# Graph attention on one core: a group's visit with itself computes ten of its sixteen blocks

### Which function is being tuned?

```python
Hn = (H - mean) * rsqrt(var + BN_EPS) * gamma + beta
Hx = Hn @ Wt + bt
e = sigmoid(Hx @ Hx.T)
Am = where(ceil(A * 0.01) > 0, e, -9e15); Am[diagonal] = 1.0
Aw = softmax(Am, axis=1)
out1 = leaky_relu(Hn @ W1 + b1)
out2 = leaky_relu(Aw @ (Hn @ W2 + b2))
x = layernorm(x + concatenate([out1, out2], axis=-1))
```

### What does the change do?

A self visit computes only the ten blocks on and above its diagonal, as two units of 640 columns: blocks (0; 0,1,2,3) and (3; 3), then (1; 1,2,3) and (2; 2,3). The six blocks above the diagonal now also go through mask_j, transpose_p, the copy and product_j, like those of a pair. Its ring slot is released only when mask_j is done too. At the start, the first group's Hx is projected ahead of the bias matmuls, which write to a score bank now.

```diff
+    OWN = (((0, (0, 1, 2, 3)), (3, (3,))), ((1, (1, 2, 3)), (2, (2, 3))))
+    OWN_ABOVE = tuple([(b, c) for b, cs in part for c in cs if c > b] for part in OWN)
+    def pieces(u):
+        gi, gj, t = groups(u)
+        if gi != gj:
+            return tuple((2 * t + h, tuple(range(GB)), h * GW) for h in range(2))
+        (b0, cs0), (b1, cs1) = OWN[t]
+        return (b0, cs0, 0), (b1, cs1, len(cs0) * P)
+    def blocks_of(u):
+        return [(b, c) for b, cs, _ in pieces(u) for c in cs]
+    def width(u):
+        return P * len(blocks_of(u))
+    def turned(u):
+        return (GW, GW) if is_pair(u // UT) else (2 * P, P)
...
@@ sync: loads of the ring
                     sp.wait_ge(adjt_ready, UT * (v - RING) + UT)
+                    if not is_pair(v - RING):
+                        sp.wait_ge(masked_j, UT * (v - RING) + UT)
...
@@ scalar: tanh, expo, copy_out
+                    nc.scalar.activation(f_b[:, u % NF, c:c + w], sc[(2 * u + h) % NSC][:, 0:w], ACT.Tanh,
...
-                for h in range(2):
-                    act.wait_ge(pt_ready, 2 * o + h + 1)
+                for h, w in enumerate(turned(u)):
+                    act.wait_ge(pt_ready, 2 * u + h + 1)
...
+                    nc.scalar.copy(p_t[:, u % 2, c:c + w], pt_ps[h][:, 0:w]).then_inc(pt_copied, 1)
...
-                if is_off(k - 1):
+                if k:
                     copy_out(k - 1)
...
@@ vector: split, mask_i, mask_j
-                f = f_b[:, u % NF, :]
+                f = f_b[:, u % NF, 0:width(u)]
...
+                stt(out=p_i[:, u % 2, 0:w], in0=adj_t[:, 0:w], scalar=0.0, in1=f_b[:, u % NF, 0:w],
                     op0=ALU.is_gt, op1=ALU.mult).then_inc(masked_i, 1)
...
+                for b, cs, f in pieces(u):
+                    w = len(cs) * P - P
+                    if w:
+                        m = stt(out=p_j[:, u % 2, c:c + w], in0=slot[:, 0, b, GW - w:GW], scalar=0.0,
+                                in1=f_b[:, u % NF, f + P:f + P + w], op0=ALU.is_gt, op1=ALU.mult)
+                    c += w
+                m.then_inc(masked_j, 1)
...
-                if is_off(k):
                     mask_j(k)
...
@@ tensor: start
-            pe.wait_ge(bn_step, 8)
+            pe.wait_ge(bn_step, 4)
             pe.wait_ge(xt_copied, NG)
-            mm(acc_i[:, 0:2 * DH], bn_bb[:, :], w12[:, :], start=True, stop=True)
-            mm(acc_i[:, 2 * DH:2 * DH + 1], wt[:, :], bn_b, start=True, stop=True).then_inc(bias_ready, 1)
...
                 mm(hx_bank[i][:, :], wt_a[:, :], xt[:, i * GW:(i + 1) * GW], start=True, stop=True
                    ).then_inc(hx_ready, 1)
                 if i == 0:
-                    pe.wait_ge(bn_step, 10)
+                    pe.wait_ge(bn_step, 8)
+                    mm(sc[2][:, 0:2 * DH], bn_bb[:, :], w12[:, :], start=True, stop=True)
+                    mm(sc[2][:, 2 * DH:2 * DH + 1], wt[:, :], bn_b, start=True, stop=True).then_inc(bias_ready, 1)
...
@@ tensor: scores, transposes, products
+                    mm(o, j_hi, hx[:, hi + i:hi + GW], start=True, stop=False)
+                    mm(o, j_hi, hx[:, lo + i:lo + GW], start=False, stop=False)
                     if gi == gj:
+                        mm(o[:, 0:P], ident_bf[:, :], big_bf[:, :], start=False, stop=False, skip_group_check=True)
+                    mm(o, j_lo, hx[:, hi + i:hi + GW], start=False, stop=True).then_inc(scores_ready, 1)
...
+                for n, (b, c) in enumerate(blocks_of(u)):
+                    m = nc.tensor.transpose(adj_t[:, n * P:(n + 1) * P], upper[:, c, b * P:(b + 1) * P], ident_bf[:, :])
...
+                for n, (b, c) in enumerate(blocks_of(u)):
+                    m = weigh(acc, c, p_i[:, u % 2, n * P:(n + 1) * P], gj * GB + b, fresh and n == 0)
...
+                for h, w in enumerate(turned(u)):
+                    if u:
+                        pe.wait_ge(pt_copied, 2 * u - 1 + h)
+                    for b in range(w // P):
+                        m = nc.tensor.transpose(pt_ps[h][:, b * P:(b + 1) * P], p_j[:, u % 2, c:c + P], ident_f[:, :])
...
+                for n, (b, c) in enumerate(blocks_of(u) if pair else OWN_ABOVE[t]):
+                    m = weigh(acc, b, p_t[:, u % 2, n * P:(n + 1) * P], gi * GB + c, pair and t == 0 and n == 0)
...
-                if is_off(k - 1):
+                if k:
                     transpose_p(k - 1)
...
-                if is_off(k - 1):
+                if k:
                     product_j(k - 1)
```

More of the change, by code:

```diff
@@ L64, in groups, with is_pair @@
         return *VISITS[u // UT], u % UT
[L66 to L71, removed]
+    def is_pair(v):
+        return VISITS[v][0] != VISITS[v][1]
+    OWN = (((0, (0, 1, 2, 3)), (3, (3,))), ((1, (1, 2, 3)), (2, (2, 3))))
[12 more added lines that the diff above has]
+        return (GW, GW) if is_pair(u // UT) else (2 * P, P)
     ROW_END = {UT * v + UT - 1: i for v, (i, j) in enumerate(VISITS) if i != j and j == NG - 1}
@@ L184, in loads_of @@
         def loads_of(v, h):
-            return sum(w % RING == v % RING and (h == 0 or is_off(UT * w)) for w in range(v + 1))
+            return sum(w % RING == v % RING and (h == 0 or is_pair(w)) for w in range(v + 1))
         flush_no = {}
@@ L211, in _ @@
                     continue
-                if v >= RING and OFF[UT * (v - RING + 1)]:
-                    sp.wait_ge(masked_j, OFF[UT * (v - RING + 1)])
+                if v >= RING:
+                    sp.wait_ge(masked_j, UT * (v - RING) + UT)
                 sp.dma_start(ring[:, s, 1, :, :], adj_rows[:, gj * GB:(gj + 1) * GB, gi * GW:(gi + 1) * GW]
@@ L346, in tanh @@
             def tanh(u):
-                for h in range(2):
+                for h, (_, cs, c) in enumerate(pieces(u)):
+                    w = len(cs) * P
                     act.wait_ge(scores_ready, 2 * u + h + 1)
[L349 to L354, removed]
+                    if u >= NF:
+                        act.wait_ge(masked_j, u - NF + 1)
+                    nc.scalar.activation(f_b[:, u % NF, c:c + w], sc[(2 * u + h) % NSC][:, 0:w], ACT.Tanh,
                                          scale=0.5 / (HS * HS)).then_inc(tanh_done, 1)
@@ L358, in expo @@
                 act.wait_ge(tanh_done, 2 * u + 2)
-                nc.scalar.activation(f_b[:, u % NF, :], f_b[:, u % NF, :], ACT.Exp, scale=0.5, bias=exp_bias
+                nc.scalar.activation(f_b[:, u % NF, 0:width(u)], f_b[:, u % NF, 0:width(u)], ACT.Exp, scale=0.5, bias=exp_bias
                                      ).then_inc(exp_done, 1)
             def copy_out(u):
-                o = OFF[u]
-                for h in range(2):
-                    act.wait_ge(pt_ready, 2 * o + h + 1)
-                    if o >= 2:
-                        act.wait_ge(prod_j_done, o - 1)
-                    nc.scalar.copy(p_t[:, o % 2, h * GW:(h + 1) * GW], pt_ps[h][:, :]).then_inc(pt_copied, 1)
+                c = 0
+                for h, w in enumerate(turned(u)):
+                    act.wait_ge(pt_ready, 2 * u + h + 1)
+                    if u >= 2:
+                        act.wait_ge(prod_j_done, u - 1)
+                    nc.scalar.copy(p_t[:, u % 2, c:c + w], pt_ps[h][:, 0:w]).then_inc(pt_copied, 1)
+                    c += w
             for i in range(NG):
@@ L407, in _ @@
             dve.wait_ge(bias_ready, 1)
-            nc.vector.tensor_scalar(bts, acc_i[:, 2 * DH:2 * DH + 1], btc, HS, ALU.add, ALU.mult).then_inc(bn_step, 1)
-            tt(b12[:, :], acc_i[:, 0:2 * DH], b12[:, :], ALU.add).then_inc(bn_step, 1)
+            nc.vector.tensor_scalar(bts, sc[2][:, 2 * DH:2 * DH + 1], btc, HS, ALU.add, ALU.mult).then_inc(bn_step, 1)
+            tt(b12[:, :], sc[2][:, 0:2 * DH], b12[:, :], ALU.add).then_inc(bn_step, 1)
             dve.wait_ge(bn_step, 10)
@@ L447, in mask_i @@
                     dve.wait_ge(prod_i_done, u - 1)
-                stt(out=p_i[:, u % 2, :], in0=adj_t[:, :], scalar=0.0, in1=f_b[:, u % NF, :],
+                w = width(u)
+                stt(out=p_i[:, u % 2, 0:w], in0=adj_t[:, 0:w], scalar=0.0, in1=f_b[:, u % NF, 0:w],
                     op0=ALU.is_gt, op1=ALU.mult).then_inc(masked_i, 1)
             def mask_j(u):
-                o = OFF[u]
                 v, t = divmod(u, UT)
+                slot = ring[:, v % RING, :, :, :]
                 if t == 0:
[L455 to L460, removed]
+                    dve.wait_ge(adj_loaded[v % RING][is_pair(v)], 16 * loads_of(v, is_pair(v)))
+                if u >= 2:
+                    dve.wait_ge(pt_ready, 2 * (u - 1))
+                if is_pair(v):
+                    stt(out=p_j[:, u % 2, :], in0=slot[:, 1, 2 * t:2 * t + 2, :].rearrange("p b n -> p (b n)"), scalar=0.0,
+                        in1=f_b[:, u % NF, :], op0=ALU.is_gt, op1=ALU.mult).then_inc(masked_j, 1)
+                    return
+                c = 0
+                for b, cs, f in pieces(u):
[3 more added lines that the diff above has]
```

(36 more changed lines are left out.)

### What does the profiler show before the change?

The page is one execution under the profiler, slowest core; times in us unless marked ns, Lnnn a source line. Parts: engine busy times, 40 slices in busy tenths (PEclk is TensorE's granted clock), DMA queues, the critical chain, the costliest instruction groups (busy, mean ns, idle before and its releaser), DMA issues.

```text
span 1150.6 us, 35887 instructions
## 1 busy us (share of the span) xinstructions
PE 1107.6 (96%) x15236; PEld 898.2 (78%) x15236; DVE 1087.3 (94%) x1058; ACT 919.5 (80%) x1345; POOL 498.7 (43%) x508
## 2 busy tenths in 40 slices
PE   5989999999999999999999999999999999999992
PEld 4667777778888888888888888888888888888872
DVE  4789999999999999999999999999999999999996
ACT  3668888888888888888888888888888888888870
POOL 1314444446400550081046037055091636397996
PEclk9999999999999999999999999999999999999997
DMA  9037777679888888888888888888888888888851
GB/s 297 2 115 247 249 249 242 223 226 321 271 260 258 257 268 262 257 255 269 262 258 269 262 263 262 270 257 265 259 257 270 257 267 257 266 257 267 268 153 37
DMA packets 147392, 279.34 MB, mean 243 GB/s; under 512 B 5472, under 2 KB 15328, under 8 KB 147232
## 3 DMA queue, kind: packets, MB, share of 16 engines
q1 hardware_dynamic: 145040, 273.43, 77.6%
q0 software_dynamic: 1040, 3.41, 0.9%
q10 hardware_dynamic: 1152, 0.20, 0.1%
HBM read 272.83 MB, written 4.19 MB: 241 GB/s over the span
## 4 chain that ended last, share of the span: by engine, by line
PE 93%; DVE 3%; issue 2%; ACT 1%; POOL 0%; ACTq 0%; DVEq 0%; POOLq 0%
PE pt_ps L652 19%; PE adj_t L614 10%; PE sc L593 10%; PE sc L594 10%; PE sc L597 10%; PE acc_j L623 8%; PE acc_i L623 7%; PE acc_j L627 6%; PE acc_i L627 5%; PE acc_j L626 1%; PE acc_j L625 1%; PE acc_i L626 1%; PE pt_ps L569 1%; PE acc_i L625 1%; DVE p_j L459 1%
## 5 line engine op out<-in xcount | busy, mean ns | idle before, releaser
L441 DVE TENSOR_TENSOR f_b<-f_b 128x1024 f16<-128x1024 f32 x272 | 389.8, 1434 | 0.0
L368 ACT COPY p_t<-pt_ps 128x512 f32<-128x512 f32 x480 | 257.3, 588 | 132.9 <-PE pt_ps L652 132.9
L354 ACT ACTIVATE f_b<-sc 128x512 f32<-128x512 f32 x544 | 324.7, 598 | 36.1 <-PE sc L597 17.4
L448 DVE SCALAR_TENSOR_TENSOR p_i<-adj_t,f_b 128x1024 f32<-128x1024 bf16 x272 | 330.5, 1215 | 8.1 <-DVE f_b L441 5.0
L359 ACT ACTIVATE f_b<-f_b,cols 128x1024 f32<-128x1024 f32 x272 | 313.5, 1152 | 8.9
L459 DVE SCALAR_TENSOR_TENSOR p_j<-ring,f_b 128x1024 f32<-128x1024 f32 x240 | 305.8, 1274 | 0.0
L652 PE MATMUL pt_ps<-ident_f,p_j 128*128 128x128 f32 x1920 | 257.0, 277 | 1.4 <-DVE p_j L459 1.4
L288 POOL TENSOR_TENSOR rden<-acc_s,minus_one 128x4 f32<-128x4 f32 x13 | 14.1, 1082 | 455.2 <-DVE acc_s L472 444.6
L593 PE MATMUL sc<-xt 128*128 128x512 f16 x544 | 206.7, 380 | 1.2 <-DVE xt L414 1.2
L652 PEld LDWEIGHTS pt_ps<-ident_f,p_j 128*128 128x128 f32 x1920 | 205.9, 141 | 1.9 <-DVE p_j L459 1.8
L594 PE MATMUL sc<-xt 128*128 128x512 f16 x544 | 206.6, 380 | 0.0
(11 more groups left out here) (108 smaller groups left out, 1532.1 us busy)
## 6 DMA issues: line engine op xcount, KB each, us to landing
ring<-in_adj_dram SPq DMA_DIRECT2D x256, 1024.0 KB, 5.5
res<-in_x_dram SPq DMA_DIRECT2D x8, 512.0 KB, 7.4
out_dram<-res POOLq DMA_DIRECT2D x13, 256.0 KB, 3.6
out_dram<-res SPq DMA_DIRECT2D x1, 768.0 KB, 4.1
wt<-in_L_gnn_Wt_dram ACTq DMA_DIRECT2D x1, 64.0 KB, 5.7
w<-in_L_gnn_W_dram ACTq DMA_DIRECT2D x2, 32.0 KB, 5.9
b<-in_L_gnn_b_dram ACTq DMA_DIRECT2D x2, 32.0 KB, 6.1
cols<-in_L_gnn_gamma_dram ACTq DMA_DIRECT2D x1, 0.5 KB, 2.9
```

The costliest lines, as they stand in the source:

```text
L354: nc.scalar.activation(f_b[:, u % NF, h * GW:(h + 1) * GW], sc[(2 * u + h) % NSC][:, :], ACT.Tanh, scale=0.5 / (HS * HS)).then_inc(tanh_do ...
L441: tt(f.bitcast(F16)[:, 0::2], f, f.bitcast(BF16)[:, 1::2], ALU.subtract).then_inc(split_done, 1)
L448: stt(out=p_i[:, u % 2, :], in0=adj_t[:, :], scalar=0.0, in1=f_b[:, u % NF, :], op0=ALU.is_gt, op1=ALU.mult).then_inc(masked_i, 1)
```

### How long did it take before?

| | before |
|---|---|
| median of 3 runs | 1151.32 us (1149.25 to 1151.93) |
| profiled execution | 1152.48 us, span 1150.6 us |
| TensorE busy | 1107.6 us (96%) |
| VectorE busy | 1087.3 us (94%) |
| ScalarE busy | 919.5 us (80%) |
| GpSimd busy | 498.7 us (43%) |
| DMA | 279.34 MB, mean 243 GB/s |
| share of TensorE in the chain that ended last | 93% |
| split, L441, 128x1024 | x272, mean 1434 ns |
| mask_i, L448, 128x1024 | x272, mean 1215 ns |
| mask_j, L459, 128x1024 | x240, mean 1274 ns |

### What was expected?

The prediction took TensorE to set the pace, with VectorE close behind. From 1151.3 us it took 9 for the self visits and 1 for the start, giving 1141.3; it predicted 1141.5 us, range 1137 to 1147.

### Did it help?

Run time went down by 1.1%.

| | before | after |
|---|---|---|
| median | 1150.83 us (1149.25 to 1151.93, 5 runs) | 1137.35 us (1136.79 to 1137.87, 5 runs) |
| profiled execution | 1152.48 us, span 1150.6 | 1137.66 us, span 1135.9 |
| ratio, 95% interval | | 0.9885 (0.9873 to 0.9897) |

The change makes the kernel 1.15% faster, 13.5 us by the medians, where 9.8 had been forecast.

What follows compares the result with a forecast made beforehand.

Steps and rivals of the forecast that it cites:

- six fp32 transposes: Self visits on TensorE: six added transposes of p_j cost 0.68 us, from eight taking 0.90 us.
- The pace setter: Row 0 with self visits: TensorE, busy all of 60 us, sets the pace; VectorE, busy 58.34, does not take over.
- The size per self visit: Each self visit gets a net 0.63 us shorter, all on TensorE.
- the savings: TensorE per self visit: score columns 0.97 us less, six adjacency transposes 0.34, six blocks of product_i 0.54.
- small matmuls keep their price per column: Self visit scores: falling from 16 blocks to 10 saves in proportion, 2.58 x 6/16 = 0.97 us.
- The first two self visits: First visits, in the start where VectorE is waited for: 16 visits give 10 us, of which 9 are counted.
- The start: Before the bias matmuls: projecting Hx first fills TensorE's gap from 24.1 to 25.14 us, about 1 us less.
- The fear of short units: Self visits: TensorE waits 1 us in each of 32 units, about 1173 us, or 1157 with half; slower 0.05.

### Why the gain was forecast, and why it was larger

**The main cause.** TensorE sets the pace while group 0 is paired with each group and each group visits itself, and computing ten blocks instead of sixteen takes work off it. A self visit loses 6 of 16 blocks of score columns (0.96 us), six transposes of the adjacency (0.34) and six blocks of the first product (0.52), and gains six fp32 transposes of the masked weights (0.72) and six blocks of the second product (0.52), a net 0.58 us by the starts in the two traces. A pair of visits took 13.26 us on TensorE before and 12.70 in most cases after. The run that shows it: with two of three score matmuls of self visits widened to 512 columns again, all else as in the changed kernel, the time went from 1137.35 to 1148.97 us. With a 384-column operation added on VectorE in each self visit it was 1137.95. With the self visits changed and the start left as it was the kernel took 1139.16 us against 1150.14 before, so they give 11.0 of the 12.8 us between 1150.14 and 1137.35.

**The pace setter: right.** The forecast took TensorE as pace setter from a window in which it was busy for 60.00 of 60 us and VectorE for 58.34. These rows are close, and they were all that the forecast had; what decided it are the two runs above, with columns put back on TensorE and work put on VectorE. That TensorE's steps from start to start, 4.06 and 4.07 us for the two units of a pair and 2.57 and 2.56 for a self visit, add up to the 13.26 us of a pair of visits proves nothing by itself: such distances hold the waits too, and add up on any engine. What they do show, with the waits view, which has no wait of TensorE between 100 and 262 us, is that these 13.26 us are all work of TensorE.

**The size per self visit: too large.** The forecast had 0.63 us, where the traces have 0.56 in most pairs of visits (13.26 to 12.70 us on TensorE) and 0.46 in the mean (13.26 to 12.80). The term that was mis-sized is what comes back on TensorE: six fp32 transposes were priced at 0.68 and take 0.72, the eight transposes of a pair's units take 0.91 and 0.94 in the unit shown instead of 0.90, and the savings are a hundredth or two smaller than priced. The rest of the way to 0.46 is in three places: two pairs of visits with one wait of TensorE each for VectorE's mask took 0.3 us more, and the last one 0.55 us. The forecast had no term for them. Over 14 pairs of visits this is 6.5 us, not 8.8.

That small matmuls keep their price per column is what makes narrow pieces worth it, and it held: 512 columns take 0.21 to 0.22 us between starts (206.42 to 206.63) and 128 columns 0.06 (207.12 to 207.18). The Trainium skill, page "TensorE: Matmul & The Clock Gate", section "Wait — 56ns, not 53.3ns?", gives 215.7 and 55.6 ns for back-to-back matmuls of these widths at the full clock; the trace agrees.

**The first two self visits: left out of the sum.** The forecast counted them as worth next to nothing (9 us for all sixteen, of which 8.8 are the 14 others), since TensorE waits for VectorE there. But VectorE's work shrank as well. The early scores of group 0 with itself, made between projections, gave 0.48 and 0.47 us, which is TensorE's columns. From the first split to the first copy of a column's sums, 24.2 us became 21.2. By distances between starts, four splits are shorter by 0.47 us each, four masks by 0.40 and the new small masks add 2.0: VectorE is 1.5 us shorter over these two visits. Most of the other 1.5 us is a wait of VectorE: before, it waited 1.34 us for the transposes of the adjacency of unit 2, which TensorE reached late, after 3.4 us of idle time and 3.4 us at half clock (69.2 to 72.6 us), and the trace of the changed kernel has neither that wait nor that fall of the clock. VectorE's timeline, before and after:

```profile
70.95 1.33 DVE L441 TENSOR_TENSOR f_b<-f_b 128x1024 f16<-128x1024 f32 x1
73.63 1.23 DVE L448 SCALAR_TENSOR_TENSOR p_i<-adj_t,f_b 128x1024 f32<-128x1024 bf16 x1 [1.34 <-issue]
```

```profile
67.15 1.39 DVE L461 TENSOR_TENSOR f_b<-f_b 128x1024 f16<-128x1024 f32 x1
68.42 1.21 DVE L469 SCALAR_TENSOR_TENSOR p_i<-adj_t,f_b 128x1024 f32<-128x1024 bf16 x1
```

So an engine that waits for another one is no reason to leave a stretch out, when the change shortens the other one too. These two visits gave 3.9 us in the traces; this is the largest part of what the forecast lacked. How much of it is the clock's was not separated: two kernels with the new self visits had the fall too, and VectorE's wait there was 0.17 and 0.76 us. The two misses have opposite signs, 2.3 us too much in the 14 repeated pairs of visits and 3.7 too little in the first two visits; that they cancel in part is luck, and so is some of the total being this near.

**The start: right in size, within its noise.** Projecting Hx ahead of the bias matmuls was forecast to give 1 us, the gap from 24.1 to 25.14 us in which TensorE had nothing to do. Done alone it gave 1.0 us (1149.17 against 1150.14, interval of the ratio 0.9981 to 0.9998). Taken out of the changed kernel it cost 1.8 us (1139.16 against 1137.35), so 1.0 is no exact price.

**The fear of short units: wrong.** The strongest way to a slower kernel was that mask, transpose, copy and product of a short unit leave TensorE waiting up to 1 us. Between 100 and 330 us TensorE waited for VectorE's masked weights just twice, 0.3 us each, ahead of its weight loads, and not once for ScalarE's copy, as the waits view (us in total, times, longest) shows. The mask of L480 is that of a pair; the short ones of self visits, L488, were never waited for:

```profile
PEld adj_t L642 <- DVE p_i L469: 0.3, 1, 0.3
PEld pt_ps L677 <- DVE p_j L480: 0.3, 1, 0.3
```

A likely reason, not tested by itself, is that a short unit's copies are short as well, 373 and 271 ns against 589, while the scores behind its transposes still last 0.92 us.

**What was not the change's.** Two parts of the difference between the spans were not repeated. Among the pairs alone the trace of before takes 847.2 us and that of after 845.5, but the old self visits with only the new start take 845.7, too, and the changed kernel with the widened score matmuls takes 847.0. The trace of before has this wait there, four times, and the one of after does not:

```profile
PE pt_ps L652 <- DVE p_j L459: 1.4, 4, 0.4
```

The other is about 1.1 us of the first 62 us, where the half-clock stretch of TensorE was shorter in the trace of after (see the last section). The profiled execution of before was itself 1.65 us above its median.

The sum by parts: 11.0 for the self visits and 1.0 for the start make 12.0 us, against 12.8 between the medians of 1150.14 and 1137.35 and 13.5 between the first two medians. The remaining 0.8 to 1.5 us are within the intervals of these ratios and were not traced to a cause. The longer or shorter stretch at half clock is a candidate. The mean clock of the whole span fits it: 0.986 to 0.989 of full speed in 21 runs of the kernel before, 0.989 or 0.990 in the five of the changed one. Among the 11 runs of the old self visits with the new start, the three at 0.989 took 1147.37 to 1147.96 us and the four at 0.987 took 1149.31 to 1150.22. But the 21 runs before show no such order (1149.29 to 1150.94 us at 0.987, 1148.50 to 1152.66 at 0.988), so it is not shown.

### What carries over to other kernels?

Price each engine's step from start to start, and see that no wait stands between the steps: an engine whose period is all work (13.26 us here) is the one to suspect, however busy its neighbour looks. Then put work back on each of the two: here 10 us on TensorE cost 11.6 us, and 7.5 us on VectorE cost 0.6. When a symmetric block is computed once instead of twice, count what comes back (here 1.24 of 1.8 us), and expect the net to be small. Count each stretch with its own pace setter, also the short one at the start, since a change that shortens several engines pays there too.

### What did the runs show of the hardware?

TensorE's clock fell to half (1.2 of 2.4 GHz) as it waited for the statistics of x or just after the wait, in each of the six traces, but the time it stayed there took one of two values. The windows view from 23 to 32 us (mean granted clock in the third column from the end), before and after:

```profile
23.00:32.00 9.00, 6.86 (x21) 4.79 (x22) 3.06 (x11) 0.69 (x1) 1.49 (x5) 0.62 0.65 252
```

```profile
23.00:32.00 9.00, 7.64 (x34) 5.67 (x35) 4.16 (x14) 1.68 (x3) 2.73 (x7) 0.81 0.66 255
```

A mean of 0.62 is 6.8 us at half clock, 0.81 is 3.4 us. The kernel before with only the new start and the one with only the new self visits also had 0.62; the changed kernel with widened score matmuls and the one with added VectorE work had 0.81. In the three traces with 6.8 us TensorE was still idle when the clock fell, and in the three with 3.4 us it had just begun (24.36 us against a fall at 24.8 after; 25.14 against 24.8 before). Three of the four traces with the new start had the shorter stretch and neither of the two with the old one, which is too few to call the start the cause, and an earlier start does not ensure it: with only the new start TensorE began at 24.05 us, after a fall at 23.06. The Trainium skill, page "TensorE: Matmul & The Clock Gate", section "What's actually happening", says that the throttled state is the default and that activity releases it; the rise while TensorE works agrees.

A second fall, some 4 us behind the first split on VectorE, did not follow from the idle time alone either. After 3.4 us of idle time ahead of the transposes of unit 1 it came in both traces of the old self visits; after 2.1 us it was absent in two traces and came in two, those with the widened score matmuls and with the added VectorE work. Windows view from 64 to 74 us of the changed kernel and of the one with added VectorE work:

```profile
64.00:74.00 10.00, 9.37 (x132) 7.78 (x133) 10.00 (x13) 6.66 (x15) 0.00 (x0) 1.00 0.56 167
```

```profile
64.00:74.00 10.00, 9.97 (x118) 8.00 (x116) 9.83 (x12) 6.22 (x14) 0.00 (x0) 0.83 0.57 180
```

With it VectorE waited 0.17 us ahead of the mask of unit 2 in the kernel with added VectorE work, 0.76 with the widened score matmuls and 1.34 before. These kernels differ in more than the clock, so the waits are no price of it; they show that 3.4 us at half clock did not cost VectorE the same each time.
